# Returned expert rows combined in attention: weighted on ScalarE, added on VectorE

## What was changed

Experts stage 0 no longer combines. Its end starts all eight loads without a wait between them, into a space of four batches' size that lies at the start of what attention will use, with semaphores that outlive the stage. Attention does the combination in two steps: ScalarE multiplies the loaded rows in place (`scale_back`, 8 instructions of 128x256 for a batch), and VectorE adds them to `g.x` (`add_back`, 2 instructions of 128x1024 for a batch). Batch 0 comes before its layer norm, batch 1 right after batch 0's normalisation, batches 2 and 3 between the tiles of the lead. In attention's SBUF the exponentials (`probs`) and `summed` now share the region that holds the loaded rows first. Experts stage 1 is as before.

```diff
+        g.route = sb("route", [P, 2, TILES])
+        g.back = nc.alloc_sbuf_tensor_at("back", [P, BATCH, 2, BT, D], F32, offset=nc.sbuf_base + 2 * 3 * D * 4)
+        g.back_here = [sem(f"back_here{b}") for b in range(BATCH)]
...
-            for b in range(BATCH):
+            for b in range(BATCH if which == 0 else 0):
+                for r in range(2):
+                    sp.dma_start(g.back[:, b, r, :, :], by_tiles(g.made_dram[r * TOKENS:(r + 1) * TOKENS, :], b)) \
+                        .then_inc(g.back_here[b], 16)
+            for b in range(BATCH if which == 1 else 0):
...
-            for b in range(BATCH):
-                if which == 1 and b == 2:
+            for b in range(BATCH if which == 1 else 0):
+                if b == 2:
...
+        early = Region(nc, ctx, "att_early", 2 * 3 * D * 4 + BATCH * 2 * BT * D * 4)
+        b_src = early("b_src", [P, 3 * D])
+        b_hi = early("b_hi", [P, 3 * D], F32R)
+        early.again()
+        probs = early("probs", [P, 3, 2, 1280])
+        summed = early("summed", [P, BT, SEQ])
...
+            def scale_back(b):
+                act.wait_ge(g.back_here[b], 32)
+                for r in range(2):
+                    for i in range(BT):
+                        t = b * BT + i
+                        last = nc.scalar.activation(g.back[:, b, r, i, :], g.back[:, b, r, i, :], ACT.Copy,
+                                                    scale=g.route[:, r, t:t + 1])
+                    last.then_inc(scaled, 1)
+
             act.wait_ge(consts, CONSTS)
             nc.scalar.activation(b_hi[:, :], b_src[:, :], ACT.Copy).then_inc(b_hi_done, 1)
+            scale_back(0)
+            scale_back(1)
             high_x(0, 0, 0)
             high_x(0, 1, 1)
...
                 high(0, i - 1)
+                if i < 3:
+                    scale_back(i + 1)
...
+            def add_back(b):
+                for r in range(2):
+                    dve.wait_ge(scaled, 2 * b + r + 1)
+                    if r:
+                        dve.wait_ge(combined, 2 * b + 1)
+                    rows = g.x[:, b * BT:(b + 1) * BT, :]
+                    nc.vector.tensor_tensor(rows, rows, g.back[:, b, r, :, :], ALU.add).then_inc(combined, 1)
+
+            add_back(0)
+            dve.wait_ge(combined, 2)
             norm.stats(dve, 0, tiles(0))
...
             normalise(0)
+            add_back(1)
             low_x(0, 0, 0)
             low_x(0, 1, 1)
             rope_a(0)
             for i in range(1, BT):
                 rope_a(i)
                 rotate(i - 1)
+                if i < 3:
+                    add_back(i + 1)
             rotate(BT - 1)
+            dve.wait_ge(combined, 2 * BATCH)
             norm.stats(dve, 1, tiles(1))
```

More of the change, by code:

```diff
@@ L275, in experts_stage @@
         margin = sb("margin", [P, TILES])
-        route = sb("route", [P, 2, TILES])
+        route = g.route if which == 0 else sb("route", [P, 2, TILES])
         chosen = sb("chosen", [P, TILES, E], F32R)
@@ L923, in attention_stage @@
         kt = sb("kt", [P, 4, SEQ], F32R)
[L924 to L929, removed]
         inv_sum = sb("inv_sum", [P, BT, H])
@@ L934, in attention_stage @@
         b_hi_done, b_row_done = sem("b_hi_done"), sem("b_row_done")
+        scaled, combined = sem("scaled"), sem("combined")
         xn_done, xt_ps, xhi_done, xlo_done = sem("xn_done"), sem("xt_ps"), sem("xhi_done"), sem("xlo_done")
```

## The computation

```python
x = x + 0.5 * _L0_ffn_ref(_layernorm(x), ...)     # top 2 of 8 experts, weighted by a softmax
x = x + _L0_attn_ref(_layernorm(x), ...)          # 16 heads, rope, causal softmax

top_vals, top_idx = jax.lax.top_k(logits, TOP_K)
routing = jax.nn.softmax(top_vals)
for e in range(E):
    y = x_glu * sigmoid(1.702 * x_glu) * (x_lin + 1.0)
    ye = y @ w2[e].T + b2[e]
    out = out + ye * sum(routing * (top_idx == e))[:, None]
```

## Baseline

| | before |
|---|---|
| median of three runs | 1300.35 us |
| the profiled execution's own time | 1293.78 us |
| its span in the profile | 1292.0 us |
| PE busy | 1046.3 us, 81% |
| DVE busy | 735.0 us, 57% |
| ACT busy | 461.9 us, 36% |
| POOL busy | 451.4 us, 35% |
| mean granted TensorE clock | 0.873 of full speed |

### Profiler output for the unedited kernel

One profiled execution on the slowest core, in us unless ns is written; L12 is line 12 of the kernel. 1 busy time (PEld: TensorE's weight loads), 2 busy tenths in 40 slices (PEclk: granted clock), 3 DMA queues, 4 the chain that ended last, 5 costly groups with the idle time before them and its releaser, 6 DMA issues. The chain is left out here.

```text
span 1292.0 us, 18069 instructions
## 1 busy us (share of the span) xinstructions
PE 1046.3 (81%) x6196; PEld 848.7 (66%) x6196; DVE 735.0 (57%) x1753; ACT 461.9 (36%) x804; POOL 451.4 (35%) x482
## 2 busy tenths in 40 slices
PE   4479983459999999444799975999879999779997
PEld 3358872346566665223578874888768888668886
DVE  5844433457777776158454445555536666655554
ACT  3323331127676766133243321323223433212222
POOL 2046652345353522010466520000137879500000
PEclk9589997667999999765899996999966998989999
DMA  9022224100000000280242231000020030000001
GB/s 327 3 72 93 83 80 137 41 1 1 2 1 18 1 18 17 58 281 8 69 161 82 83 130 58 1 1 1 1 78 1 1 66 1 1 0 18 16 2 33
DMA packets 38524, 66.03 MB, mean 51 GB/s; under 512 B 8195, under 2 KB 29732, under 8 KB 38054
## 3 DMA queue, kind: packets, MB, share of 16 engines
q1 hardware_dynamic: 30758, 43.90, 10.8%
q0 software_dynamic: 7680, 20.98, 5.0%
HBM read 43.89 MB, written 20.97 MB: 50 GB/s over the span
## 5 line engine op out<-in xcount | busy, mean ns | idle before, releaser
L1645 PE MATMUL ps<-had_xt,w 128*128 128x512 f32 x768 | 192.7, 401 | 4.7 <-DVE had_xt L136 4.7
L1645 PEld LDWEIGHTS ps<-had_xt,w 128*128 128x128 f32 x768 | 142.1, 191 | 35.7 <-DVE had_xt L136 5.5
L1471 DVE CUSTOM_DVE_ANT_0 ps<-ps,att_mask 128x128 f32<-128x128 f32 (+3 forms) x256 | 119.1, 517 | 39.7 <-PE ps L1123 39.5
L543 PE MATMUL ps<-moe_w,moe_narrow_xb 128*128 x480 | 126.9, 401 | 0.0
L440 POOL DMA_INDIRECT moe_xs<-xn_rows,moe_index x80 | 81.2, 1015 | 129.0 <-DVE moe_index L820 85.7
L1709 DVE TENSOR_TENSOR had_gated<-ps,had_sig 128x512 f32<-128x512 f32 x64 | 44.3, 692 | 121.1 <-ACT had_sig L1680 121.1
L446 POOL DMA_INDIRECT made_rows<-moe_units_made,moe_index x80 | 81.6, 1020 | 88.8 <-ACT moe_units_made L653 71.3
L1680 ACT ACTIVATE had_sig<-ps 128x512 f32<-128x512 f32 x64 | 38.2, 597 | 187.8 <-PE ps L1645 187.8
L543 PEld LDWEIGHTS ps<-moe_w,moe_narrow_xb 128*128 128x128 f32 x480 | 92.7, 193 | 19.1
L837 DVE TENSOR_TENSOR moe_narrow_xb<-ps,moe_narrow_xb 128x512 fp32r<-128x512 f32 x40 | 27.7, 692 | 134.1 <-ACT moe_narrow_xb L635 113.0
L1350 ACT ACTIVATE att_early_probs<-ps 128x384 f32<-128x384 f32 (+1 forms) x192 | 90.9, 527 | 29.0 <-PE ps L1138 27.7
(11 more groups left out here) (250 smaller groups left out, 2275.8 us busy)
## 6 DMA issues: line engine op xcount, KB each, us to landing
moe_w<-in_moe SPq DMA_DIRECT2D x16, 768.0 KB, 8.7
moe_w<-made_rows SPq DMA_DIRECT2D x16, 512.0 KB, 4.9
xn_rows<-moe_wide_xn SPq DMA_DIRECT2D x8, 512.0 KB, 9.4
x<-x_turned SPq DMA_DIRECT2D x8, 512.0 KB, 7.9
x<-in_x SPq DMA_DIRECT2D x4, 512.0 KB, 5.4
x_turned<-x SPq DMA_DIRECT2D x4, 512.0 KB, 2.9
moe_narrow_later<-in_w SPq DMA_DIRECT2D x4, 512.0 KB
x_turned<-x SPq DMA_DIRECT2D x1, 2048.0 KB, 8.4
```

The source lines that it names most:

```text
L543: last = nc.tensor.matmul(h_bank(j, i), xb[a][:, j % 2, i, k, :], weight(c), start=False, stop=(k == KC - 1 and c == 1))
L1471: last = nc.vector.tensor_tensor_reduce(g.ps[:, a, col:col + n], g.ps[:, a, col:col + n], mask[:, SEQ - n:SEQ], -1.0, 3.0e38, ALU.add, ALU ...
L1645: last = nc.tensor.matmul(g.ps[:, bank(n, half), :], w[a][:, k, c * P:(c + 1) * P], xt[low][:, b % 2, k, :], start=(k == 0 and q == 0), st ...
```

## A guess before measuring

A serial chain from the last scatter through combination, barrier and constants to batch 0's norm and lead was taken to bound the kernel. With -4 us at the front and +4 in the lead, it predicted 1299.5 us, between 1294 and 1303.

## Measured

The edit hardly moved the run time (+0.38%).

The changed kernel takes 1304.85 us in the median of 32 runs (1293.01 to 1318.2), the kernel before 1298.05 us in the median of 32 (1291.38 to 1305.33). The ratio, estimated from the fast runs of both alone and so not the quotient of these medians, is 1.0038, with a 95% interval from 1.002 to 1.0057: slower by 4.9 us, between 2.6 and 7.4.

What follows compares the result with a forecast made beforehand.

Steps and rivals of the forecast that it cites:

- The lead: First projection to loop start: scaling batches 2 and 3 delays ScalarE's projection evictions, adding 4 us.
- The sum: Whole kernel: -4 us before TensorE's first transpose, +4 before the loop, so the loop starts within a microsecond of before.
- VectorE's additions in the lead: Between first projection and loop start: adding batches 2 and 3 was given no time of its own in the 4 us.
- ScalarE's two blocks: Scaling batches 2 and 3 ahead of the projection's evictions: 2.6 to 3.0 us each, about 2 us each not hidden.
- The front: Attention's start, up to TensorE's first transpose: it comes about 4 us earlier.
- 11 us won on the constants: Attention's start: constants land near 227 us instead of 238.48, so 11 us are won, not 16.
- 7 for weighting, adding and norm: Batch 0 before its norm: 8 activations at 0.33 to 0.38 us, an addition of about 1.2; 7 us with the norm.
- The constants behind the rows: Queue at attention's start: constants wait behind 4.2 MB of returned rows, about 12 us from 213 at 350 GB/s.
- The later stages: The loop itself and all stages after it: unchanged.
- The way to slower that was named: Before the loop: scalings and VectorE's additions wholly unhidden, 4 us each, constants later; 1304.5 us. Slower by over 0.3%: 0.10.

## Looking back

### Why the prediction was wrong

The prediction said 1299.5 us, no measurable change, from a front about 4 us earlier and a lead about 4 us longer. The kernel became slower by 4.9 us (2.6 to 7.4).

Here the front is the stretch from the issue of the first load of returned rows to TensorE's first transpose of batch 0. The lead is the stretch from the first projection matmul of batch 0 to the first transpose of its stacked q, where the loop starts.

**The main cause.** The weighting and adding of batches 2 and 3 was put into the lead of attention, where ScalarE, GpSimd and VectorE pass one tile to the next in series and TensorE waits for the end. There it lengthened the lead from 23.65 to 28.35 us, 4.7 us, while the first projection came only 1.2 us earlier, counted from the first load. With this work left out the lead took 23.45 us; with it moved in full into the loop's first steps, the lead took 22.46 us and the kernel stood at 0.9997 of before (0.9964 to 1.0031). With it moved there and the constants issued ahead of half of the rows, the kernel stood at 0.9957 (0.9929 to 0.9985). Of the 4.9 us measured, 3.5 stand in this stretch of the trace. The other 1.4 us lie within the interval. One part of them may be the clock: in the profile of the changed kernel TensorE reached its upper clock about 1 us earlier in the lead than in that of the kernel before, and without that the added work would have shown as 5.7 us. A share of the clock in later stages is neither shown nor excluded: its mean was 0.8705 over 33 runs of the changed kernel and 0.8725 over 35 runs of the one before, taken at another time, and at 1.1 us for 0.001, the slope of those runs, that would be about 2 us, an estimate.

**The steps that failed.** The sum was -4 us at the front and +4 in the lead, so nothing. The traces have -1.5 us to the first transpose, +0.3 from there to the first projection, and +4.7 in the lead: +3.5. The failed terms are the front's gain, 1.5 us in place of 4, and VectorE's additions in the lead, which the sum put at nothing and which cost about 2 us.

**The lead (cost foreseen, its parts not).** I said that about 2 us of each of ScalarE's two blocks can't be hidden, 4 us in all. Compared from the same instruction on, ScalarE's second eviction of a projection, at which the clock has reached its upper level in all of these kernels, the weighting alone added 3.35 us, the additions alone 2.29, and both together 5.69. So ScalarE's part was somewhat less than foreseen, and that the sum came near 4.7 us is in part luck: the missing additions were partly made up by the clock that rose earlier. The additions cost that much although VectorE had been idle there, because GpSimd's four subtractions beside them took 5.22 us in place of 2.93, 2.29 us more. Each block of eight weightings took 3.29 us, where 2.6 to 3.0 were counted.

**The front (the term that failed most).** I said that TensorE's first transpose comes 4 us earlier, as 11 us won on the constants less 7 for weighting, adding and norm. It came 1.5 us earlier, counted from the first load. Both terms were mis-sized:

- The constants were to land at about 227 us, 15.1 us after the first load, and landed 17.04 us after it: 9.6 us won, not 11. SyncE's late arrival at attention's barrier isn't what held them. Attention was to begin at 217.6 us, 5.7 us after the first load, once eight loads are issued, and began 9.8 us after it, since a single issue took up to 2.84 us:

```profile
L417 SPq DMA_DIRECT2D back<-made_rows x8: 377/733/2841, 212.5 to 219.6; - x8
```

  (the three numbers are the least, the median and the largest length in ns). Before, where the loads came four at first and the others later, none took over 0.51 us. But the constants were all issued by 224.68 us, and the queue was full of rows until after 226 us, so this delay lay hidden behind the rows.
- The stretch from the constants to the transpose was 3.24 us before and took 11.30: 8.1 us more, where the sum took off 7. (Read as the length of the whole stretch, 7 us would have made the transpose 7.7 us earlier, not 4.) It holds the split of the bias, eight activations, two additions, and then the whole norm, of which only the end had stood behind the constants before. In it is also a collision that I had not seen: GpSimd's addition of epsilon took 0.20 us before and 1.40 us now, and it ends 0.05 us after VectorE's `b_row`, which starts inside it. It took 1.40 or 1.41 us in all seven changed kernels. That it waited for VectorE is read from the two spans, and wasn't tested.

**The constants behind the rows (right in kind, 1.9 us short).** I said that the constants stand in the queue behind 4.2 MB of returned rows. That holds, though they landed 1.9 us later than I had put it. The windows view of the changed kernel shows the queue full almost to the end (DMA share 1.10, 345 GB/s) and then running dry, with the constants read at 229.49:

```profile
224.00:226.00 2.00, 0.00 (x0) 0.00 (x0) 0.00 (x0) 0.00 (x0) 2.00 (x4) 0.50 1.10 345
226.00:228.00 2.00, 0.00 (x0) 0.00 (x0) 0.00 (x0) 0.00 (x0) 0.85 (x2) 0.50 0.81 252
```

With the constants issued ahead of half of the rows they landed after 12.10 us, while the other half of the rows was still being loaded. This agrees with what the Trainium skill says in "DMA: Bandwidth & Descriptors", section "Queues, rings and completion order": on each DMA engine the descriptors of a queue are consumed in ring order.

**The later stages (no change seen, and the profile alone would mislead).** The rest of attention took 273.75 us against 273.66. Yet the two profiled spans differ by 0.7 us only, since the linear attention, with the same matmuls, ran at a mean granted clock of 0.88 in the changed kernel and 0.84 in the one before, 246.08 us against 253.94. With only the issue of the constants moved, the same rest of attention took 277.73 us at 0.89 against 273.75 at 0.91. Such swings in untouched stages are as large as the effect or larger; the ratio over many runs and the stretch itself have to be read instead.

**The way to slower that was named** had the ScalarE blocks and the additions whole in the lead, 4 us each, and the constants later still, at 1304.5 us; being slower by over 0.3% had a chance of 0.10. The time was near it, but on a different sum, so the hit is luck: the lead grew by 4.7 us (5.7 from the second eviction on) and not by 8, and the rest is the front, which gained little.

### What to carry to other kernels

Taking work off a stage's end pays only by what the next wait then allows: here about 16 us of combination and waiting went away, and constants behind the rows in one queue, the weighting, adding and norm of batch 0 behind them, and a serial lead took all of it back. Put small transfers that everything waits for ahead of bulk ones, and put deferred work where its engines wait for a third one for long, not between the links of a chain, even where one engine shows gaps there: work given to an idle engine can still slow its neighbour on the chain. With both done, the same idea took 0.9957 of the time before (0.9929 to 0.9985). And compare two traces from an instruction behind the clock's rise: here that turned a scatter of 1 us into agreement within 0.02 us.

### What the runs showed of the hardware

- SyncE's issue of a 512 KB load takes 0.36 to 0.51 us while few are under way (four in 2.03 us), but eight in a row took 7.09 to 8.59 us in five kernels, one issue up to 2.84 us. Whoever waits for SyncE at a barrier waits for that too: attention began 1.3 us after the last of the eight issues.
- VectorE additions of two SBUF operands and GpSimd's element-wise work slow each other: GpSimd's 128x256 subtraction took 1.70 and 1.78 us beside additions and 0.72 to 0.75 without them. Who pays varies: one pair of 128x1024 additions took 3.44 us beside two subtractions, the next one 2.54, its usual time, beside one that took 1.78. The Trainium skill names this contention in "SBUF — State Buffer", section "Who interferes with whom": a VectorE instruction with two SBUF inputs contends with a GpSimd instruction that reads SBUF.
- The time of one and the same kernel goes with the mean granted clock: over 33 runs of the changed kernel it falls by 1.1 us, over 35 runs of the one before by 0.8 us, for each 0.001 that the clock is higher, in a range from 0.862 to 0.883. Over those 33 runs the times spread by 19 us, and about 70% of their variance goes with the clock.
- TensorE's clock rises from 0.50 to 1.00 early in the lead, but not at a fixed instruction: the second eviction behind it comes 5.83 to 7.02 us after the first projection matmul in eight kernels. Why it varies is open.
